# Attention with a later expert stage: the turn of the next step's maxima, from the end of a step to its middle

## What was changed

On TensorE the turn of the maxima for step s+1 is issued behind the first pair of shifted scores (heads 2 and 3), the scores beside them and what stands between, and ahead of the weighing; before, it was behind the second pair. ScalarE copies it to `qshift` between its exponentials of heads 3 and 0; before, behind that of head 1. The order of the banks follows.

```diff
@@ b_names @@
                 names += [FRONT_BETWEEN[s]] if s in FRONT_BETWEEN and not last else []
+                names += [("m", s)] if not (last and s + 1 >= STEPS) else []
                 names += [("x", s, 0), ("x", s, 1)]
-                names += [("m", s)] if not (last and s + 1 >= STEPS) else []
@@
-        def pe_after(pe, b, par, s, first, last):
+        def pe_next_max(pe, b, par, s, last):
 
             if not (last and s + 1 >= STEPS):
                 mb, mpar, ms = later(b, par, s, 1)
                 pe_b_wait(pe, b, ("m", s))
                 pe.wait_ge(max_lo, mb * STEPS + ms + 1)
                 pe_turn_max(pe, b_slot(b, ("m", s)), mpar, ms)
+
+        def pe_after(pe, b, par, s, first, last):
+
@@ pe_batch @@
                 pe_between(pe, b, par, s, first, last)
+                pe_next_max(pe, b, par, s, last)
                 if s > 0:
                     pe_weigh(pe, b, par, s - 1)
@@ act_batch @@
+                if not (last and s + 1 >= STEPS):
+                    act_copy_max(act, (s + 1) % STEPS, b_slot(b, ("m", s)), b_at(b, ("m", s)))
                 act_exp(act, b, s, 0)
                 act_exp(act, b, s, 1)
-                if not (last and s + 1 >= STEPS):
-                    act_copy_max(act, (s + 1) % STEPS, b_slot(b, ("m", s)), b_at(b, ("m", s)))
```

## The computation

```python
x = x + jnp.tanh(g_xattn[0]) * xattn(_layernorm(x), ctx_512)   # 8 batches, T=256, C=128, 16 heads of 8
x = x + jnp.tanh(g_ffn[0]) * ffn(_layernorm(x))                # 8 experts, top 2
# xattn: causal self attention plus cross attention, joined ahead of one projection
att = jnp.einsum('bhqd,bhkd->bhqk', q, k) * scale
att = jnp.where(causal[None, None], att, -jnp.inf)
y = jnp.einsum('bhqk,bhkd->bhqd', jax.nn.softmax(att, axis=-1), v)
attc = jnp.einsum('bhqd,bhkd->bhqk', qc, kc) * scale
y = y + jnp.einsum('bhqk,bhkd->bhqd', jax.nn.softmax(attc, axis=-1), vc)
```

## Baseline

| | before |
|---|---|
| median of 3 runs | 465.83 us (462.4 to 466.92) |
| profiled execution, its time | 465.83 us |
| its span | 464.1 us |
| PE busy | 409.3 us (88%) |
| DVE busy | 317.2 us (68%) |
| ACT busy | 262.4 us (57%) |
| POOL busy | 241.8 us (52%) |
| chain that ended last | PE 76%, ACT 10%, issue 7%, POOL 3%, DVE 3% |

### One profiled run, no edit

One profiled execution on the slowest core, in us unless ns is written; L12 is line 12 of the kernel. 1 busy time (PEld: TensorE's weight loads), 2 busy tenths in 40 slices (PEclk: granted clock), 3 DMA queues, 4 the chain that ended last, 5 costly groups with the idle time before them and its releaser, 6 DMA issues.

```text
span 464.1 us, 11335 instructions
## 1 busy us (share of the span) xinstructions
PE 409.3 (88%) x3376; PEld 277.5 (60%) x3376; DVE 317.2 (68%) x574; ACT 262.4 (57%) x551; POOL 241.8 (52%) x470
## 2 busy tenths in 40 slices
PE   2489889888899898898898887898999999999996
PEld 1255556556556556565565555476777777777774
DVE  7765666666666667666666776395977787696654
ACT  2037676776776676676767666343444445444443
POOL 4725547446454563554474365063655656565552
PEclk9978999999999999999999997598999999999999
DMA  5622514216016025133142100000000000000000
GB/s 144 197 73 68 162 41 159 72 42 201 28 62 203 13 86 166 40 105 121 40 160 66 36 0 2 2 0 0 1 1 24 0 1 4 19 0 1 23 1 23
DMA packets 22432, 27.74 MB, mean 60 GB/s; under 512 B 2944, under 2 KB 16768, under 8 KB 22400
## 3 DMA queue, kind: packets, MB, share of 16 engines
q1 hardware_dynamic: 22400, 27.35, 18.9%
HBM read 17.90 MB, written 9.44 MB: 59 GB/s over the span
## 4 chain that ended last, share of the span: by engine, by line
PE 76%; ACT 10%; issue 7%; POOL 3%; DVE 3%; DMA 1%; ACTq 0%; DVEq 0%; POOLq 0%
PE psum L358 18%; PE psum L735 13%; PE psum L671 11%; PE psum L336 10%; ACT probs L1013 5%; PE psum L773 4%; ACT qshift L1036 4%; PE psum L660 3%; PE psum L378 2%; PE psum L713 2%; PE psum L653 2%; PE psum L779 2%; PE psum L654 1%; PE psum L744 1%; PE psum L716 1%
## 5 line engine op out<-in xcount | busy, mean ns | idle before, releaser
L1013 ACT ACTIVATE probs<-psum 128x384 f32<-128x384 f32 (+1 forms) x256 | 125.6, 543 | 79.3 <-PE psum L670 52.3
L617 POOL TENSOR_TENSOR y_lo<-y,y_hi 128x512 fp32r<-128x512 f32 x63 | 82.1, 1303 | 68.9 <-ACT y_hi L577 67.6
L908 DVE TENSOR_REDUCE rowmax<-psum 128x4 f32<-128x1024 f32 x64 | 78.1, 1223 | 27.2 <-PE psum L654 26.8
L905 DVE TENSOR_REDUCE rowmax<-psum 128x6 f32<-128x768 f32 x64 | 61.2, 957 | 48.8 <-PE psum L660 48.3
L671 PE MATMUL psum<-qshift,kstack 32*128 32x256 f32 x384 | 65.2, 356 | 26.4 <-ACT qshift L1036 25.2
L584 ACT ACTIVATE silu<-psum 128x512 f32<-128x512 f32 x64 | 38.3, 599 | 74.6 <-PE psum L358 74.3
L671 PEld LDWEIGHTS psum<-qshift,kstack 32*128 32x128 f32 x384 | 37.4, 188 | 60.0 <-ACT qshift L1036 35.0
L526 DVE TENSOR_TENSOR gated<-silu,psum 128x512 f32<-128x512 f32 x64 | 43.9, 686 | 34.2 <-PE psum L358 30.8
L1154 POOL TENSOR_SCALAR_AFFINE_SELECT probs<-probs 128x256 f32<-128x256 f32 x128 | 49.8, 408 | 30.1 <-ACT probs L1013 29.4
L735 PE MATMUL psum<-probs,vext 128*32 128x256 f32 (+1 forms) x1024 | 63.9, 368 | 0.9 <-POOL probs L1154 0.7
L1140 POOL CAST mpad<-rowmax 128x8 fp32r<-128x8 f32 x64 | 12.7, 199 | 89.0 <-DVE rowmax L908 46.8
(11 more groups left out here) (126 smaller groups left out, 747.1 us busy)
## 6 DMA issues: line engine op xcount, KB each, us to landing
parts<-part SPq DMA_DIRECT2D x32, 256.0 KB, 2.3
qstack<-parts SPq DMA_DIRECT2D x48, 128.0 KB, 2.8
kstack<-parts SPq DMA_DIRECT2D x48, 128.0 KB, 2.8
w_stage<-w12t SPq DMA_DIRECT2D x8, 384.0 KB, 3.4
x_all<-x SPq DMA_DIRECT2D x1, 896.0 KB, 6.1
out<-x_all SPq DMA_DIRECT2D x3, 256.0 KB, 2.5
ctxT<-ctx_in SPq DMA_DIRECT2D x8, 64.0 KB, 2.2
out<-x_all SPq DMA_DIRECT2D x2, 128.0 KB, 1.9
```

The costliest lines, as they stand in the source:

```text
L617: nc.gpsimd.tensor_tensor(y_lo[:, e % 2, k, :], y[:, e % 2, k, :], y_hi[:, e % 2, k, :].bitcast(F32), ALU.subtract).then_inc(y_split, 1)
L905: op = nc.vector.tensor_reduce(rowmax[:, s % 4, heads, 0:3], slot[:, :, 0:3 * P].rearrange("p j (c k) -> p j c k", k=P), AX_X, ALU.max)
L908: op = nc.vector.tensor_reduce(rowmax[:, s % 4, heads, 0::3], slot.rearrange("p j (t k) -> p j t k", k=T), AX_X, ALU.max)
L1013: nc.scalar.activation(probs[:, GH * (s % 2) + j, 0:width], b_slot(b, name)[:, 0:width], ACT.Exp, scale=SCALE).then_inc(b_free, 1)
```

## Expected

TensorE, issuing in order, was taken to bound the attention stage (28.76 us busy of 32.56 per batch). Gains and losses summed to about +1.4 us per batch, 11 to 12 us over eight batches: 477 us (469 to 486).

## Timing with the edit

The edit cost 10.8% of the run time.

| | before | after |
|---|---|---|
| median | 466.66 us (12 runs, 462.40 to 470.07) | 523.99 us (12 runs, 512.89 to 531.03) |
| span of the profiled execution | 464.1 us | 513.7 us |
| mean granted TensorE clock in it | 0.965 | 0.892 |
| PE busy in it | 409.3 us | 456.8 us |
| DVE, ACT, POOL busy | 317.2, 262.4, 241.8 us | 319.1, 264.4, 240.9 us |

The ratio is 1.108 (95% interval 1.1015 to 1.1144): slower. It compares only the executions within 1.5% of the fastest of each kernel, so it is lower than that of the medians. The number of matmuls is the same, 3376, and yet PE is busy 47.5 us more, while the other engines do what they did. So there are two questions: where TensorE waits, and why its work takes longer.

What follows compares the result with a forecast made beforehand.

Steps and rivals of the forecast that it cites:

- The plain steps: Two steps per batch: the turn waits for GpSimd's write of the maxima before the weighing, losing 0.95 us each.
- The step with a short projection: One step per batch, a short projection partly filling the gap between half steps: loses 0.3 us.
- the two forecast as about even: Two steps per batch with scores from the unmasked attention: weighing starts near 127.95 instead of 127.80, about even.
- The filled steps: Three steps per batch where projections, values or transposes fill the gap: the removed qshift wait gains 0.1 to 0.35 us.
- No work was added: Whole change: the prediction said it adds no work and gave this no term in the sum.
- The strongest way to the other side: Maxima ready sooner, only removed waits of about 0.6 us on most steps stay: 458 us; faster by over 1%: 0.08.

## Looking back

### Why the prediction was wrong

The direction was right; size and range were not: 477 us (469 to 486) were forecast and 523.99 us measured.

**The main cause.** Turning the maxima in front of the weighing makes TensorE, which works in program order, wait for maxima that exist only 1.95 us behind their scores. That costs twice. At full clock it lengthens a batch from 32.53 to 34.88 us, 19 us over eight batches. And the idle time in front of the turn lets TensorE's granted clock fall from 1.00 to 0.50: the attention stage has about 102 us at half clock (20 us before). The sum of the waits grew little: in a batch at full clock TensorE waited 3.5 us for `qshift` before, in six pieces of at most 0.62 us, and after the change 2.8 us for the maxima and 1.2 us for VectorE's reduction, in six pieces of up to 1.19 us. With the same waits filled by useless matmuls the kernel took 488.18 us, a ratio of 1.045 to the kernel before, where the change itself has 1.108 (1.0305 to 1.0597 and 1.1015 to 1.1144): so about 4.5% is the late maxima in the new order and about 6% the clock. With the wait taken away, by turning older maxima that were there already, and the order as in the changed kernel, it took 462.59 us (the kernel before on the same chip: 467.63 us) and 31.88 us in a batch.

**The step that failed: the sum was one of durations at full clock.** The prediction added up crossings ("about +1.4 us" in a batch, "11 to 12 us" in all) from rows that all have a clock of 1.00, and took that clock for granted, although it named the new idle time itself. The clock of the kernel before was 1.00 through nearly the whole stage with waits of up to 0.62 us in most steps. What was not seen is that this was a state that the kernel could lose: with about half a microsecond of waiting added in two crossings of a batch, and no move of the turn, it took 487.33 us, although that lengthens the eight batches by 8 us only. Of the missed 47 us in the medians, 36 us are what filling the idle time gave back; most of the rest is the sum at full clock, which was 19 us and not 11 to 12.

Page "TensorE: Matmul & The Clock Gate" of the Trainium skill, section "A second HAM failure mode: psum-queue depth-cycling", describes a kernel whose short idle times between groups of matmuls made the clock swing between its two levels. The traces here agree: the clock fell to 0.50 behind waits of 0.4 to 1.4 us, again and again, while with the waits filled by matmuls the five windows of 40 us between 60 and 260 us have means of 0.96 to 1.00.

**The plain steps were right.** Two plain steps (from 4 to 5 and from 6 to 7) were to lose 0.95 us each; at full clock they lost 0.88 and 0.77. The rows used for it, the end of the maxima's write against the start of the weighing plus the turn's own half microsecond, carried. The step with a short projection (forecast +0.3) came out at +0.26, the two forecast as about even at -0.12 and +0.11.

**The filled steps were mis-sized.** They were to gain 0.1 to 0.35 us each because projections and values would cover the wait for the maxima. Measured: -0.07, +0.01 and +0.51. The prediction had TensorE idle for `qshift` before each step, but it did so in six of eight. In the first two of these steps there was next to nothing to gain, as TensorE was at work on projections when `qshift` came. In the third, from step 3 to 4, VectorE's reduction holds the bank that the next scores need. The scores started 3.03 us behind the weighing before the change (143.80 against 140.77) and 3.05 us after it (165.73 against 162.68): the removed wait for `qshift` had a wait for VectorE right behind it. Timeline of the kernel after:

```profile
165.73 0.32 PE L652 MATMUL psum<-kstack,qstack 32*128 32x128 f32 x2 [0.64 <-DVE rowmax L912]
```

The turn, which used to be done before these scores, now comes behind them on top, half a microsecond. With the waits filled, moving VectorE's residual addition behind the reduction changed nothing (487.76 us against 488.18 us, and 5.35 us for this crossing instead of 5.36), because the next bank then waited for VectorE.

**No work was added, and yet TensorE was busy longer.** At full clock a batch has 30.75 us of TensorE's busy time instead of 28.76, for the same 336 matmuls. The prediction had put this at nothing. With older maxima in the same new order it was 30.30 us, with only the wait moved in the order before 28.91 us: most of it goes with the new order and not with the wait. What makes it up stays open.

**The strongest way to the other side** was 458 us, if the maxima were ready when the turn asks for them. With older maxima, which are ready, the kernel took 462.59 us, a ratio of 0.994 to the kernel before. That the two are close is partly luck: the prediction counted removed waits of about 0.6 us on most steps, and in the trace of the kernel before these are 45 waits in the attention stage, 25 us in all, not the 8 us that it took off. Only 0.65 us in a batch came back (32.53 to 31.88), because TensorE's busy time grew by 1.54 us and waits for VectorE's reduction came. For fresh maxima the condition does not hold.

What stays open is how much a given wait costs through the clock: the changed kernel took 512.89 to 531.03 us from run to run, and no run here separates how the falls depend on the length of the waits from how they depend on their number.

### What to carry to other kernels

Before moving a consumer forward on an engine that works in order, measure from the trace how long behind its source its input is ready, and compare that with the work left in between; the wait that is removed at the old place is worth only what no other wait right behind it covers. When a change adds idle time to TensorE, even half a microsecond a few times per batch, a sum of durations at full clock is a lower bound: look at the granted clock of every stretch, and price the same stretch at half clock too. If TensorE's busy time grows with the same number of matmuls, compare first the granted clock and then the same stretch at full clock in both kernels: here about 31 of 47.5 us went with the clock and 16 with the new order. Filling the idle time with matmuls that nobody reads shows in one run what the clock costs.

### What was not expected of the hardware

In the kernel before with only the wait moved, the granted clock fell behind waits of 0.62 and 0.51 us, about 0.7 us of matmuls apart. The stretch from 80 to 114 us, with waits of the same two kinds, had 1.00, with TensorE busy 29.33 of 34.00 us. Nor does the sum of the waits tell the two states apart: between 60 and 260 us TensorE waited 22.8 us in all in the kernel before, where the clock stayed at 1.00, and 20.0 us in the changed kernel, where it fell again and again. A crossing from step 4 to 5 of the changed kernel took 4.29 us at full clock and 6.00 us at half. And twenty-two extra matmuls in a batch made the kernel 36 us faster in the medians than the same kernel without them.
